# Pair scores: layer 3 taken for four steps at a time, and two of 128 rows moved from VectorE to ScalarE

### What does this kernel compute?

```python
h = jnp.einsum('bsd,fd->bsf', xn, W1)                               # 16 x 256 x 128
pair = jax.nn.relu(h[:, :, None, :] - h[:, None, :, :] + b1)        # layer 1: 16 x 256 x 256 x 128
pair = jax.nn.relu(jnp.einsum('bijf,gf->bijg', pair, W2) + b2)      # layer 2: 128 -> 64
sim = jnp.einsum('bijg,og->bijo', pair, W3)[..., 0] + b3[0]         # layer 3: 64 -> 1
sim = sim.at[:, diag, diag].set(0.0)
_, top_idx = jax.lax.top_k(sim, 25)                                 # 25 keys for each query
...                                                                 # attention of 32 heads over these keys
```

### What was edited?

`dve_rows` gives VectorE one row less at steps 5 and 15 of a half batch, 79 of 128 in place of 81, and ScalarE one more at each. Layer 3 had one group of two steps at each even step (its first group of a batch at step 5); now it has two groups, one right behind the other, at steps 6, 10, 14, 18, 22, 26 and 30 of a batch and at step 2 of the next. The last two groups of the last batch stay where they were.

```diff
         def dve_rows(s):
 
-            return (7, 7, 7, 3, 7, 7, 2, 3, 5, 6, 3, 7, 2, 5, 5, 5)[s % STEPS]
+            return (7, 7, 7, 3, 7, 6, 2, 3, 5, 6, 3, 7, 2, 5, 5, 4)[s % STEPS]
...
-                if s == L3_BEHIND + 1:
-                    layer3(b, 0)
-                elif s % 2 == 0 and s > L3_BEHIND:
+                if s % 4 == 2 and s > L3_BEHIND:
+                    layer3(b, (s - L3_BEHIND) // 2 - 1)
                     layer3(b, (s - L3_BEHIND) // 2)
-                elif s % 2 == 0 and s < L3_BEHIND and b:
-                    layer3(b - 1, GROUPS + (s - L3_BEHIND) // 2)
+                elif s == 2 and b:
+                    layer3(b - 1, GROUPS - 2)
+                    layer3(b - 1, GROUPS - 1)
```

### Where does the old version spend its time?

One profiled execution on the slowest core, in us unless ns is written; L12 is line 12 of the kernel. 1 busy time (PEld: TensorE's weight loads), 2 busy tenths in 40 slices (PEclk: granted clock), 3 DMA queues, 4 the chain that ended last, 5 costly groups with the idle time before them and its releaser, 6 DMA issues.

```text
span 1756.8 us, 30003 instructions
## 1 busy us (share of the span) xinstructions
PE 1646.0 (94%) x9012; PEld 714.7 (41%) x9012; DVE 1550.9 (88%) x4410; ACT 1405.0 (80%) x2580; POOL 1031.5 (59%) x1009
## 2 busy tenths in 40 slices
PE   7989989999999999999999999999999999998998
PEld 6732222222222222222222222222222599987887
DVE  6888879999999998999999999999899688857888
ACT  5679878999988988888989889989899787944342
POOL 3307766666666666666666666666666534465555
PEclk9999999999999999999999999999999999999999
DMA  5723111111111111111111111111131266532343
GB/s 185 255 79 110 62 50 41 51 44 47 44 50 48 43 50 43 50 41 50 44 48 44 50 49 43 47 44 38 44 93 37 66 213 206 176 125 73 114 120 109
DMA packets 80280, 137.38 MB, mean 78 GB/s; under 512 B 22160, under 2 KB 46608, under 8 KB 80144
## 3 DMA queue, kind: packets, MB, share of 16 engines
q0 software_dynamic: 31744, 69.27, 14.5%
q1 hardware_dynamic: 48400, 66.43, 11.7%
HBM read 95.76 MB, written 39.85 MB: 77 GB/s over the span
## 4 chain that ended last, share of the span: by engine, by line
PE 43%; ACT 40%; DVE 4%; another core or an unknown queue 3%; issue 2%; DMA 2%; POOL 0%; SPq 0%; POOLq 0%; DVEq 0%; ACTq 0%
PE ps L920 24%; ACT arena L1111 21%; ACT arena L1148 17%; PE ps L960 12%; PE ps L932 6%; DVE arena L1346 1%; DMA arena<-slot_inputs 1%; PE ps L980 1%; ACT ps L1153 1%; PE ps L1010 1%; DVE hTs_low L1717 0%; DMA arena<-xn_rows 0%; DVE arena L1735 0%; ACT hTe_high L1224 0%
## 5 line engine op out<-in xcount | busy, mean ns | idle before, releaser
L754 POOL DMA_INDIRECT arena<-kv_rows,gidx x800 | 808.2, 1010 | 514.8 <-issue 226.8
L920 PE MATMUL ps<-arena,w2t 128*64 128x512 f32 x4096 | 969.3, 603 | 68.2 <-ACT arena L1148 47.9
L1346 DVE TENSOR_SCALAR arena<-arena 128x256 f32<-128x256 f32 x2592 | 802.4, 373 | 83.4 <-PE ps L920 47.8
L1148 ACT ACTIVATE arena<-ps,b 128x1024 f32<-128x1024 f32 x512 | 567.3, 1108 | 142.2 <-PE ps L920 102.2
L1111 ACT ACTIVATE arena<-arena 128x256 f32<-128x256 f32 x1504 | 655.4, 508 | 0.6 <-PE ps L884 0.6
L920 PEld LDWEIGHTS ps<-arena,w2t 128*64 128x64 f32 x4096 | 283.2, 136 | 746.6 <-issue 699.3
L932 PE MATMUL ps<-arena,w3win 128*32 128x512 f32 x2048 | 277.4, 606 | 2.3 <-issue 2.1
L932 PEld LDWEIGHTS ps<-arena,w3win 128*32 128x32 f32 x2048 | 41.4, 108 | 213.2 <-issue 171.5
L830 POOL DMA_INDIRECT arena<-slot_outputs,slot_get x64 | 69.1, 1080 | 27.8 <-issue 16.0
L1260 ACT ACTIVATE off_diag<-ps 128x512 f32<-128x512 f32 (+1 forms) x24 | 14.3, 595 | 78.1 <-PE ps L960 31.7
L706 POOL DMA_INDIRECT slot_inputs<-arena,slot_put x40 | 41.8, 1046 | 57.8 <-issue 49.8
(11 more groups left out here) (162 smaller groups left out, 1922.1 us busy)
## 6 DMA issues: line engine op xcount, KB each, us to landing
arena<-kv_rows,gidx POOLq DMA_INDIRECT x800
slot_inputs<-arena SPq DMA_DIRECT2D x16, 640.0 KB, 4.0
arena<-slot_inputs SPq DMA_DIRECT2D x40, 256.0 KB
slot_outputs<-arena SPq DMA_DIRECT2D x40, 256.0 KB
arena<-in_L_attn_x_dram SPq DMA_DIRECT2D x16, 256.0 KB, 3.0
xn_rows<-arena SPq DMA_DIRECT2D x16, 256.0 KB, 3.9
arena<-in_L_attn_x_dram SPq DMA_DIRECT2D x8, 512.0 KB
arena<-xn_rows SPq DMA_DIRECT2D x8, 512.0 KB
```

The costliest lines, as they stand in the source:

```text
L754: pool.indirect_dma_start(out=kvg[:, h, r, :], out_offset=None, in_=kv_dram, in_offset=bass.IndirectOffsetOnAxis(ap=gidx[:, h, r:r + 1], a ...
L920: last = nc.tensor.matmul(ps_l2(n)[v * G2:(v + 1) * G2, u, :], w2t[:, :], r1[:, n % R1, 4 * u + 2 * v:4 * u + 2 * v + 2, :], start=True, s ...
L1148: nc.scalar.activation(r2[:, n % R2, :].rearrange("p (u n) -> p u n", u=2), ps_l2(n), ACT.Relu, bias=b2[:, 0:1]).then_inc(r2_done, 1)
L1346: row = nc.vector.tensor_scalar(r1[:, (b * BSTEPS + s) % R1, k, :], h_rows(b, 0), h_rows(b, 1)[:, at:at + 1], 0.0, ALU.add, ALU.max)
```

### How long did it take before?

| | |
|---|---|
| time before, median of 3 runs | 1764.66 us (1764.37 to 1769.24) |
| the profiled execution's own time | 1758.58 us |
| its span | 1756.8 us |
| TensorE matmul busy in the span | 1646.0 us (94%) |
| VectorE busy | 1550.9 us (88%) |
| ScalarE busy | 1405.0 us (80%) |
| TensorE's granted clock, mean | 0.997 |
| layer 2, 4096 matmul records | 969.3 us |
| layer 3, 2048 matmul records | 277.4 us |

### Did it help?

The kernel now needs 0.79% more time.

The changed kernel took 1776.85 us (median of 10 runs, 1769.73 to 1780.37); the kernel before took 1763.08 us in the 10 runs beside it. The ratio is 1.0079, 95% interval 1.0057 to 1.0101: slower by 0.8%, where 1749 us had been predicted, and outside the range of 1727 to 1770 us.

A forecast was written before the change was run, and what follows sets the result against it. It took the pair stage's chain of waits to pass between TensorE and ScalarE, hardly touching VectorE. Sum: 1764.7 - 9 - 10 + 13 - 10 = 1749 us, between 1727 and 1770.

The forecast's parts named there:

- A switch saved is 0.15 us, 19 us of TensorE, half of it on the path: Pair stage: 128 fewer switches into layer 3 save 19 us of TensorE, about half on the path: -9 us.
- One layer 3 leaves the stretch that TensorE sets, -10 us: Steps 12 to 1: one layer 3 of 1.00 us leaves each of 32 half batches; a third counted, -10 us.
- The row at step 5 costs 13 us, VectorE gives back 10: Step 5's row in ScalarE's own stretch: +13 us; step 15's in slack; VectorE sheds 64 rows: -10 us.
- The way to the other side: ScalarE sets the pace, both rows cost 26 us, layer 3 lumps make it wait: 1790 us; slower by over 0.3%: 0.16.

### Why was the prediction wrong?

**What happened, outright.** Layer 3 in pairs is what made the kernel slower. With the pairs alone it took 1760.09 us against 1748.07, ratio 1.0044 (1.0007 to 1.0081); with the two rows alone, 0.9967. The main cause that the runs show is the pair at the end of a batch. Counted from layer 2 of the same step, which is what VectorE's rows follow, it finishes 0.85 us later than the single layer 3 did (1.85 against 1.00 us), just as VectorE comes to take the scores, and there were only 0.43 us of room. In the full kernel TensorE's signals often arrive late, up to 5.5 us after its work, and with half of GpSimd's gathers left out they hardly ever do. So a shift of 0.85 us became seven waits of 4.6 us in the mean (32.4 us in all, before: one of 3.9 us), in five of which layer 3 had ended 4.4 to 5.5 us earlier. TensorE starved behind them (4.18 us in the one looked at), and behind four of them its clock stood at 1.2 GHz for 3.4 us each. Taking the scores one step later, with every pair kept, gave a ratio of 1.0023 where the changed kernel had 1.0079; taking only the last pair apart gave 1.0027.

This is not the whole of it. The two variants that spare the take are still 9 and 11 us slower than the rows alone on the same chip, so the other pairs cost about as much as the one at the take. With the scores taken a step later even the undisturbed batches take 80.0 us where they take 79.5 with the rows alone, and TensorE waits 58.7 us for ScalarE's relu where it waited 29.9. And the two parts do not add up: 1.0044 times 0.9967 is 1.0011, not 1.0079. Either each makes the other worse (a VectorE with fewer rows comes sooner to the take), or the two chips differ; no run decides this.

**"A switch saved is 0.15 us, 19 us of TensorE, half of it on the path."** The saving was there: two layer 3 in a row took 1.85 us in place of 2.00, and layer 3 as a whole 247.9 us in place of 277.4. The failed steps are this "half of it on the path" and, more, that the sum had no term for what the last pair of a batch delays (below). The chain of the kernel before names TensorE for 43% of the span, and the prediction read this as TensorE's work setting the pace. Part of it was late signals. In the kernel before ScalarE stood 4.06 us in front of a relu of layer 2 for step 255, counted from 0. Up to then it had begun 255 of them (ScalarE's busy time and count for this line alone, then clock, DMA share and GB/s):

```profile
0.00:747.00 747.00, 282.45 (x255) 0.99 0.24 74
```

and TensorE had issued 257 steps of eight records:

```profile
0.00:744.90 744.90, 487.40 (x2056) 141.77 (x2056) 0.99 0.24 74
```

with this around it:

```profile
740.37 3.65 PE L920 MATMUL ps<-arena,w2t 128*64 128x512 f32 x16
...
744.95 1.94 PE L920 MATMUL ps<-arena,w2t 128*64 128x512 f32 x8
747.05 0.35 DVE L1346 TENSOR_SCALAR arena<-arena 128x256 f32<-128x256 f32 x1 [1.66 <-PE ps L920]
747.05 1.11 ACT L1148 ACTIVATE arena<-ps,b 128x1024 f32<-128x1024 f32 x1 [4.06 <-PE ps L920]
```

The 16 records at 740.37 are steps 255 and 256; step 255 was done near 742.3 us and reported at 747.05. A wait of ScalarE that lasts over 2 us beyond the end of its layer 2 stands in 24 of the 26 half batches of steps 64 to 479, and a shorter layer 3 does not remove it. With 12 of 25 gathers left out no wait of ScalarE for layer 2 was longer than 0.8 us from 300 to 1250 us, TensorE was busy for 200.00 of 200 us, and the kernel before itself fell by 6.6%. There pairs and rows together gained 6.1 us. With all gathers, the pairs alone brought an undisturbed batch from 80.3 to about 80.0 us, some 5 us over the kernel, where the term had 9; the disturbed batches lost more than that.

**"One layer 3 leaves the stretch that TensorE sets, -10 us."** This looked at the pair at step 14 only. It missed that the pair at step 2 delays the report for which VectorE waits at step 5. That take was short of room in the kernel before (0.43 us in most batches; no wait in 12 of 16 takes, but 0.8 to 3.9 us in the other four), and nothing in the sum had a term for it. In place of -19 us for both terms on layer 3, the pairs alone cost 12 us by the medians.

**"The row at step 5 costs 13 us, VectorE gives back 10."** With both rows moved alone the kernel took 1745.15 us against 1748.07, ratio 0.9967: a net of -3 us, where these two terms had +3. The error of 6 us is a size and a sign, but small. ScalarE had a late-signal wait of over 2 us in nearly every half batch that could absorb a row of 0.40 us; that it did is argued, not shown.

**The way to the other side.** The prediction did name layer 3 in lumps of 2 us as part of the way to a slower kernel, but as a wait of ScalarE, and joined to a cost of the rows that the runs did not show. The engine that waited was VectorE, at one instruction in 32 steps. For the rest of the loss, the 9 to 11 us that are left without the waits at the take, lumps are not ruled out.

**What stays open.** Against the rows alone, the changed kernel with its scores taken a step later is still 9 us slower on the same chip (1754.33 to 1745.15), with 20.5 against 3.4 us at the half level and 0.5 us more in each undisturbed batch; which pair does this was not tried. Of the 51.2 us at the half level in the changed kernel only 13.7 stand right behind a wait at the take; 23.9 us belong to two stretches that nothing here explains. That the late signals come from GpSimd's gathers is shown by leaving half of them out; whether it is GpSimd's issuing or the transfers behind it is not, as both were halved. Nor is it shown that the late signals turn the pairs from a gain into a loss by the take alone, as thinning changes every wait of the stage. That the waits at the take make the clock fall was read from the order of events at four takes of one trace, not by a run with the clock held. And the changed kernel was timed on another chip than the four variants of it, so the steps between their ratios are good to their intervals of about 0.4% at best.

### What carries over to other kernels?

Before counting work saved on an engine that the chain names, compare when its work ended with when the next engine was released; where the gap is microseconds, the signal and not the work was the limit at that place. When work is batched, look up every instruction that waits for the last item of the batch, for it is the one that gets later: here a batching that saved 0.15 us a pair delayed one report by 0.85 us where there were 0.43 us of room, and the kernel lost 0.8%. And where GpSimd gathers back to back, look at the gathers before tuning the other engines: leaving half of them out gave 6.6% here, though with another output; spreading them was not tried.

### What did the runs show of the hardware?

While GpSimd issued gathers every 1.26 us, many of TensorE's completion signals came late and in bunches, up to 5.5 us after the matmuls (196 of 375 recorded ones were over 0.06 us off the end of any step); with 13 of 25 gathers nearly all came on time (383 of 395 within 0.06 us). The kernel before got 114.9 us shorter by it. In the changed kernel's trace there is also a stretch in which TensorE issued only one record of layer 2 every 2.1 us, with VectorE and ScalarE idle for about 10 us:

```profile
406.81 0.88 PE L920 MATMUL ps<-arena,w2t 128*64 128x512 f32 x1 [1.52 <-issue]
408.97 1.01 PE L920 MATMUL ps<-arena,w2t 128*64 128x512 f32 x1 [1.28 <-issue]
...
415.49 1.11 ACT L1148 ACTIVATE arena<-ps,b 128x1024 f32<-128x1024 f32 x1 [9.82 <-remote]
```

It began (404.70 us) before the clock fell (407 us). A second one stands near 828 us. Each comes with a clock at the half level (10.2 and 13.7 us). No run here explains them.
